# The third MLP bias is added as a slot's rows leave PSUM, and the last 512 queries of attention are summed in two banks

### Which function is being tuned?

```python
B, T, D, NH, HD, DR = 2, 1024, 128, 16, 8, 32
xn = layernorm(x)
# attention
c_kv = xn @ W_kv_down
scores = (q @ k.T + q_rope @ k_rope.T) / sqrt(HD + DR)      # causal
attn = softmax(scores) @ v @ W_o
# experts: E = 8, FF = 256, two per token
topv, topi = top_k(xn @ Wg.T, 2);  w = softmax(topv)
comb = sum over the two of one_hot(topi) * w                # token x expert
h = silu(xn @ W1[e].T + b1[e]) * (xn @ W2[e].T + b2[e])
eo[e] = h @ W3[e].T + b3[e]
ffn = sum over e of eo[e] * comb[:, e]
out = x + attn + ffn
```

### What does the change do?

b3 is passed as a 128 x 1024 array (every partition the same, 512 KB), loaded by the sync queue into memory that the q and k planes have left, and scaled once by ACT. DVE's eviction of a slot's rows becomes a sum with the slot expert's 128 columns of it, whose offset DVE reads from a table. The routing weights are neither multiplied out, transposed (L926) nor multiplied with b3 (L958). PV of a key tile is one run of columns, behind the second head's scores. The last 512 queries of the last group are summed in banks 7 and 3, 256 queries in each; each half is evicted, transposed, divided, transposed, projected, summed and stored by itself.

```diff
@@ -82,6 +82,7 @@
 OUT_AFTER = 3
+FINAL = ((0, 2), (2, 4))
 XIN = 4
...
@@ -125,7 +126,7 @@
-ACT_TAKES = ("turn", "aT", "cT")
+ACT_TAKES = ("turn", "aT")
...
@@ -185,21 +186,26 @@
             turned = want
-        if n == NG * NCOL - NCOL:
-            here += [("cT", B - 1, 0)]
-        if NG * NCOL - 5 <= n < NG * NCOL - 2:
-            here += [[("aT", B - 1, 0)], [("wo", B - 1, 0)], [("cT", B - 1, 1)]][n - (NG * NCOL - 5)]
+        if NG * NCOL - 5 <= n < NG * NCOL - 3:
+            here += [[("aT", B - 1, 0)], [("wo", B - 1, 0)]][n - (NG * NCOL - 5)]
         if g % GPB == 0 and g and 2 <= k < 6:
             b, c = g // GPB - 1, (k - 2) // 2
-            here += [("aT", b, c), ("cT", b, c)] if k % 2 == 0 else [("wo", b, c)]
+            here += [("aT", b, c)] if k % 2 == 0 else [("wo", b, c)]
...
         slots.append(here)
-    tail = [("oT", NG - 1, 1)] + [("aT", B - 1, 1), ("wo", B - 1, 1)]
+    early, late = (("oT", NG - 1, 1, *piece) for piece in FINAL)
+    tail = [early, ("aT", B - 1, 1, *FINAL[0]), late, ("wo", B - 1, 1, *FINAL[0]), ("aT", B - 1, 1, *FINAL[1]),
+            ("wo", B - 1, 1, *FINAL[1])]
     return first, slots, tail
...
+
+def tiles_of(item):
+
+    return item[3:] if len(item) == 5 else (0, TPC)
...
@@ -231,6 +237,8 @@
     def ring_bank(r):
+        if r >= len(ring_order) - len(tail):
+            return 2 if tiles_of(ring_order[r]) == FINAL[0] else 0
         return 2 * (r % 2) if r < wide_ring else 2
...
@@ -305,6 +310,7 @@
         planes1 = sb("planes1", [PART, 4, T], F16)
+        b3_all = planes1.rearrange("p k t -> p (k t)").bitcast(F32)[:, 0:E * D]
         with ExitStack() as scope:
...
@@ -377,8 +383,8 @@
         logit_done = sem("logit_done")
-        gate_ready, gap_ready, gexp_done, comb_ready = (
-            sem(n) for n in ("gate_ready", "gap_ready", "gexp_done", "comb_ready"))
+        gate_ready, gap_ready, gexp_done, b3_scaled = (
+            sem(n) for n in ("gate_ready", "gap_ready", "gexp_done", "b3_scaled"))
         sel_ready = sem("sel_ready")
...
@@ -419,6 +425,13 @@
+        def experts_of(engine, which, s, n):
+
+            _, values = nc.values_load_multi_w_load_instructions(
+                etab[0:1, which, bass.ds(s, n)], engines=[engine], min_val=0, max_val=(E - 1) * (FF, D)[which],
+                skip_runtime_bounds_check_because="DVE has clamped the expert to E - 1")
+            return values
+
...
@@ -483,11 +496,13 @@
             def store_out(b):
-                for c in range(CPB):
-                    n = b * CPB + c
-                    sp.wait_ge(*taken(ring_at["wo", b, c]))
-                    sp.wait_ge(mixed, TOPK * TPC * (n + 1))
-                    sp.dma_start(ov[n], acc[:, n * TPC:(n + 1) * TPC, :]).then_inc(out_sem, 16)
+                for item in ring_order:
+                    if item[0:2] == ("wo", b):
+                        n = b * CPB + item[2]
+                        t, z = tiles_of(item)
+                        sp.wait_ge(*taken(ring_at[item]))
+                        sp.wait_ge(mixed, TOPK * (TPC * n + z))
+                        sp.dma_start(ov[n][:, t:z], acc[:, n * TPC + t:n * TPC + z, :]).then_inc(out_sem, 16)
...
@@ -498,6 +513,8 @@
+            sp.wait_ge(qk_store[1], 16)
+            sp.dma_start(b3_all, b3).then_inc(ld_b3, 16)
             sp.wait_ge(v_ready, NC)
...
@@ -623,7 +640,6 @@
             act.dma_start(rope_c[:, :, :], rope).then_inc(ld_rope, 16)
-            act.dma_start(b3_sb[:, :], b3).then_inc(ld_b3, 16)
             for b in range(B):
...
@@ -688,10 +704,9 @@
                         ins = act.activation(two, bank(b0).bitcast(F16), ACT.Copy)
-                    elif item[0] == "aT":
-                        ins = act.activation(attn_t[:, item[2], :], bank(b0), ACT.Copy)
                     else:
-                        ins = act.activation(comb_t[:, :], bank(b0, p1=E), ACT.Copy)
+                        a, z = (PART * t for t in tiles_of(item))
+                        ins = act.activation(attn_t[:, item[2], a:z], bank(b0, a, z), ACT.Copy)
                     ins.then_inc(ring_act, 1)
...
@@ -700,6 +715,15 @@
+
+            def final_rows(piece):
+
+                t, z = FINAL[piece]
+                act.wait_ge(pv_done, NG * NCOL - TPC + z)
+                if piece == 0:
+                    act.wait_ge(ring_ready, ring_at["oT", NG - 2, 1] + 1)
+                act.activation(o_sb[:, 1, t * PART:z * PART], bank((7, 3)[piece], t * PART, z * PART), ACT.Copy
+                               ).then_inc(o_done, 1)
...
@@ -710,6 +734,8 @@
             act.wait_ge(gate_ready, 1)
+            act.wait_ge(ld_b3, 16)
+            act.activation(b3_all, b3_all, ACT.Copy, scale=A2).then_inc(b3_scaled, 1)
             u = 0
...
@@ -742,8 +768,10 @@
                                 output_rows(CPB * g - 1)
-            output_rows(CPB * NG - 1)
-            ring_results(tail)
+            final_rows(0)
+            ring_results(tail[:2])
+            final_rows(1)
+            ring_results(tail[2:])
...
@@ -881,7 +902,9 @@
                 b0 = ring_bank(r)
-                if r >= 2:
+                if r >= len(ring_order) - len(tail) + 2:
+                    pass
+                elif r >= 2:
                     pe.wait_ge(*taken(r - 2 if r < wide_ring else r - 1))
...
@@ -909,22 +932,16 @@
                     q = item[1] * CPB + item[2]
-                    pe.wait_ge(o_done, q + 1)
-                    for t in range(TPC):
+                    pe.wait_ge(o_done, q + 1 + (item[3:] == FINAL[1]))
+                    for t in range(*tiles_of(item)):
                         mm = pe.transpose(bank(b0, t * PART, (t + 1) * PART),
...
                 elif kind == "aT":
-                    _, b, c = item
-                    pe.wait_ge(*taken(ring_at["oT", GPB * (b + 1) - 1, c]))
-                    for t in range(TPC):
+                    _, b, c, *piece = item
+                    pe.wait_ge(*taken(ring_at[("oT", GPB * (b + 1) - 1, c, *piece)]))
+                    for t in range(*tiles_of(item)):
                         mm = pe.transpose(bank(b0, t * PART, (t + 1) * PART), attn[:, c * TPC + t, :],
                                           identf[:, :])
-                elif kind == "cT":
-                    _, b, c = item
-                    pe.wait_ge(comb_ready, 1)
-                    for t in range(TPC):
-                        mm = pe.transpose(bank(b0, t * PART, (t + 1) * PART, p1=E),
-                                          comb[:, b * KT + c * TPC + t, :], identf[:, :])
                 elif kind == "count":
...
@@ -948,41 +965,34 @@
                 else:
-                    _, b, c = item
-                    pe.wait_ge(*taken(ring_at["aT", b, c]))
-                    pe.wait_ge(*taken(ring_at["cT", b, c]))
-                    for t in range(TPC):
-                        tile = b * KT + c * TPC + t
-                        pe.matmul(bank(b0, t * PART, (t + 1) * PART), attn_t[:, c, t * PART:(t + 1) * PART],
-                                  w("wo"), start=True, stop=False)
-                        mm = pe.matmul(bank(b0, t * PART, (t + 1) * PART),
-                                       comb_t[:, t * PART:(t + 1) * PART], b3_sb[:, :],
-                                       start=False, stop=True)
+                    _, b, c, *piece = item
+                    pe.wait_ge(*taken(ring_at[("aT", b, c, *piece)]))
+                    for t in range(*tiles_of(item)):
+                        mm = pe.matmul(bank(b0, t * PART, (t + 1) * PART), attn_t[:, c, t * PART:(t + 1) * PART],
+                                       w("wo"), start=True, stop=True)
                 mm.then_inc(ring_ready, 1)
-            def prob_values(n, half):
+            def prob_values(n):
...
                 tile = KT * (g // GPB) + kt
-                tiles = (BANK - at) // PART
-
-                middle = at if kt == 0 else at + (tiles + 1) // 2 * PART
-                a, z = ((at, middle), (middle, BANK))[half]
-                if a == z:
-                    return
                 pe.wait_ge(exp_done, exps(n + 1))
...
                     pe.wait_ge(o_done, q)
-                for j in range(G4):
-                    mm = pe.matmul(bank(7, a, z, p0=32 * j, p1=32 * j + HD + 1),
-                                   v_aug[:, tile, G4 * (g % GPB) + j, :], probs[:, n % 3, j, a:z],
-                                   start=(kt == 0), stop=(kt == TPC * (c + 1) - 1))
-                if z == BANK:
-                    mm.then_inc(pv_done, 1)
+                pieces = [(7, at, BANK, TPC * (c + 1) - 1)]
+                if q == CPB * NG - 1:
+                    pieces = [(b, max(at, t * PART), z * PART, c * TPC + z - 1)
+                              for b, (t, z) in zip((7, 3), FINAL) if at < z * PART]
+                for b, a, z, end in pieces:
+                    for j in range(G4):
+                        mm = pe.matmul(bank(b, a, z, p0=32 * j, p1=32 * j + HD + 1),
```

(75 more changed lines are left out.)

### What did one profiled run look like?

One profiled execution on the slowest core, in us unless ns is written; L12 is line 12 of the kernel. 1 busy time (PEld: TensorE's weight loads), 2 busy tenths in 40 slices (PEclk: granted clock), 3 DMA queues, 4 the chain that ended last, 5 costly groups with the idle time before them and its releaser, 6 DMA issues.

```text
span 442.6 us, 8971 instructions
## 1 busy us (share of the span) xinstructions
PE 378.4 (85%) x3272; PEld 201.4 (46%) x3273; DVE 285.2 (64%) x597; ACT 242.3 (55%) x426; POOL 121.2 (27%) x149
## 2 busy tenths in 40 slices
PE   0998676868889989993998999989999999988886
PEld 0478232323433433441447888855534334333334
DVE  4786787878898777671664555564679878881010
ACT  1356092426656556772776344363666665767840
POOL 1100362001886850220020000017036537412020
PEclk9999769869999999996899999999999999999995
DMA  8959253710371183267110111229204801101000
GB/s 290 368 215 178 47 112 70 162 22 1 75 183 47 52 187 90 60 136 107 49 47 1 47 47 47 64 81 190 39 7 94 149 17 28 39 2 49 1 25 24
DMA packets 35995, 38.21 MB, mean 86 GB/s; under 512 B 3408, under 2 KB 27608, under 8 KB 35320
## 3 DMA queue, kind: packets, MB, share of 16 engines
q1 hardware_dynamic: 33608, 32.84, 30.8%
q0 software_dynamic: 2048, 4.20, 3.9%
q10 hardware_dynamic: 304, 0.70, 0.4%
HBM read 13.48 MB, written 11.67 MB: 57 GB/s over the span
## 4 chain that ended last, share of the span: by engine, by line
PE 58%; DVE 12%; DMA 9%; issue 8%; POOL 6%; SPq 3%; ACT 3%; DVEq 0%; POOLq 0%; ACTq 0%
PE ps L981 12%; PE ps L1032 9%; PE ps L891 5%; POOL xbuf L591 5%; PE ps L841 5%; DVE maxima L1332 4%; DVE maxima L1327 4%; PE ps L901 3%; PE ps L831 3%; PE ps L832 2%; PE ps L833 2%; PE ps L892 2%; DMA xin<-xbuf 2%; PE ps L958 2%; PE ps L956 2%
## 5 line engine op out<-in xcount | busy, mean ns | idle before, releaser
L732 ACT ACTIVATE probs<-ps 128x512 f32<-128x512 f32 (+1 forms) x304 | 166.4, 577 | 109.4 <-PE ps L1032 104.9
L1327 DVE TENSOR_REDUCE maxima<-ps 128x1 f32<-128x1024 f32 (+3 forms) x128 | 128.8, 1022 | 47.6 <-PE ps L894 46.1
L613 POOL TENSOR_SCALAR_AFFINE_SELECT probs<-probs 128x512 f32<-128x512 f32 x64 | 41.1, 643 | 240.2 <-ACT probs L732 237.3
L981 PE MATMUL ps<-probs,v_aug 128*9 128x256 f32 (+2 forms) x1280 | 90.8, 364 | 5.3 <-ACT o_sb L702 2.5
L1032 PE MATMUL ps<-stack_b 122*128 122x512 f16 (+3 forms) x288 | 79.8, 331 | 0.3 <-ACT probs L732 0.2
L1332 DVE TENSOR_REDUCE maxima<-ps 128x2 f32<-128x256 f32 (+1 forms) x64 | 50.8, 822 | 15.8 <-PE ps L903 15.5
L891 PE MATMUL ps<-stack_b 120*128 120x512 f16 x96 | 37.7, 392 | 10.2 <-DVE maxima L1327 9.8
L981 PEld LDWEIGHTS ps<-probs,v_aug 128*9 128x9 f32 x1280 | 20.7, 88 | 44.9 <-issue 24.0
L675 ACT ACTIVATE silu<-ps,b_e,scales 128x256 f32<-128x256 f32 x48 | 24.5, 560 | 29.7 <-PE ps L833 29.7
L1279 DVE SCALAR_TENSOR_TENSOR hid<-ps,b_t,silu 128x256 f32<-128x256 f32 x48 | 21.0, 480 | 28.8 <-PE ps L841 24.3
L1032 PEld LDWEIGHTS ps<-stack_b 122*128 122x128 f16 x288 | 24.7, 98 | 23.1 <-issue 8.1
(11 more groups left out here) (163 smaller groups left out, 464.9 us busy)
## 6 DMA issues: line engine op xcount, KB each, us to landing
stack_b<-rope_s SPq DMA_DIRECT2D x12, 512.0 KB
xbuf<-zeros SPq DMA_DIRECT2D x1, 3072.0 KB, 21.2
stack_b<-rope_s SPq DMA_DIRECT2D x12, 256.0 KB
xin<-xbuf SPq DMA_DIRECT2D x24, 128.0 KB, 2.4
ybuf<-xs SPq DMA_DIRECT2D x6, 512.0 KB, 3.2
raw<-w SPq DMA_DIRECT2D x2, 1024.0 KB, 8.9
qkbuf<-planes SPq DMA_DIRECT2D x2, 1024.0 KB, 5.4
stack_a<-rope_s SPq DMA_DIRECT2D x6, 256.0 KB, 6.3
```

The lines of the kernel that those rows point to most:

```text
L613: pool.affine_select(out=p, in_=p, compare_op=ALU.is_ge, fill=0.0, base=0, pattern=[[0, G4], [1, PART]], channel_multiplier=-1).then_inc(m ...
L732: act.activation(probs[:, n % 3, j0:j0 + heads, at:BANK], bank(sbank[u], 0, heads * width).rearrange("p (j n) -> p j n", j=heads), ACT.Exp ...
L981: mm = pe.matmul(bank(7, a, z, p0=32 * j, p1=32 * j + HD + 1), v_aug[:, tile, G4 * (g % GPB) + j, :], probs[:, n % 3, j, a:z], start=(kt = ...
L1327: ins = dve.tensor_reduce(maxima[:, g % 2, j, i:i + 1], ps[:, b0 * BANK:b0 * BANK + (i + 1) * PART], AX.X, ALU.max)
```

### How fast was the old version?

| | |
|---|---|
| time, median of 3 runs | 443.54 us (442.21 to 445.09) |
| profiled execution, its own time | 444.41 us |
| its span | 442.6 us |
| mean granted TensorE clock | 0.949 |
| PE busy | 378.4 us, 85% |
| DVE busy | 285.2 us, 64% |
| ACT busy | 242.3 us, 55% |

### Faster or slower?

| | before | after |
|---|---|---|
| time, median | 443.81 us (442.21 to 445.09) | 430.75 us (430.0 to 432.43) |
| runs | 4 | 4 |
| profiled execution, its own time | 444.41 us | 430.0 us |
| its span | 442.6 us | 428.2 us |
| mean granted clock | 0.949 | 0.948 |

What follows compares the result with a forecast made beforehand. PE was taken to bound the kernel where the change acts, with DVE's maxima sharing the bound before the experts. The terms 6 + 4.8 + 5.9 = 16.7 us led to a forecast of 427.5 us, range 422 to 434.

Steps and rivals of the forecast that it cites:

- b3's products: On PE: 7.0 us saved in the stream, counted as 6, plus 2.9 us for four L958 pairs at the end.
- PV in one run: PV on PE: 64 joins of two runs at 0.12 us each, 4.8 us counted, 3.4 of them after the experts.
- the wait: PV on PE: reaching the wait on bank 7's eviction one score block later was estimated to cost little extra.
- The end: After the last key tile: 2.9 us from four L958 pairs and about 3 us from overlapping halves, 5.9 us together.
- DVE and the expert loop: Expert loop: DVE's eviction becomes a sum with a looked-up offset, 24 times; cost put at 0 given DVE's idle time.
- The way to the other side: Expert loop: DVE 1.8 us a slot pair over its idle time adds 21.6 us, about 449; slower by over 1%, 0.02.
- b3's load and scaling at 0: ACT's scaling of b3 and the 512 KB load come while ACT idles, so they cost 0.
- The first half: Before the experts: 32 PV joins at less than half value, as DVE's maxima share the bound; 1.4 us.

Runs made afterwards that it cites:

- the kernel with one bank: The changed kernel with the last 512 queries summed in one bank and finished whole, as before the change; 430.76 us, ratio 0.9661.

### Why the prediction came out near, and which step was wrong

The time was forecast at 427.5 us (422 to 434) and came at 430.75; faster was the right side. (The forecast's terms add up to 16.7 us, which from the 443.54 us it started from gives 426.8, not 427.5.) The main cause of the 13.1 us is that b3's products left PE. With PV in one run and one end in both kernels, moving b3 from PE to DVE's eviction took the time from 444.86 to 430.76 us. In the old kernel PV in one run alone gave 0.8 us (ratio 0.9982, interval across 1), and finishing in halves left the ratio where it was (0.9661 without, 0.9674 with).

- **b3's products: right mechanism, too small a term.** The forecast had 7.0 us of PE time in the stream, counted as 6, and 2.9 at the end. The products stood in turns with the projection's, and each turn cost both: four projection tiles take 0.89 us alone and took 4 x 0.42 in turns. Counted so, 9.4 us of PE left the stream (12 x (0.41 + 0.42 - 0.22) + 4 x 0.53), and the end lost 3.7 us by b3 alone (13.3 to 9.6). Putting b3's four products behind the projection's four, with all eight still there, made the old kernel 6.4 us faster (438.86 against 445.22 us), so up to half of b3's price was the turns. The Trainium skill, in "TensorEngine Tiling (Array Packing)", section "Key Properties", states that changing the tiling mode drains TensorE; weights of 8 rows beside weights of 128 fit that, and the loads that start only about when the other kind's matmuls end (0.2 us behind the start of the last one) agree with it. No run here varied the number of rows, so that it is the mode that matters is not shown.
- **PV in one run: the joins were near, the wait was the step that failed.** The forecast had 64 joins at 0.12 us, 4.8 us counted (3.4 of them behind the experts), with "little extra for reaching the wait on bank 7's eviction one score block later". The series of matmuls has a fixed price of about 0.12 us at its start (256 columns 0.55 us, 512 columns 0.98). In two of a group's eight key tiles that were split the two runs already followed each other, and 256 and 128 columns took 0.77 us there against 0.76 joined; that leaves 6 a group. With the wait where it was, the stretches between evictions of bank 7 are indeed 0.7 us a group shorter than in the old kernel (22.02 for 22.73 us and 9.86 for 9.87), 2.9 us for the four groups behind the experts. The wait was misplaced: a run's first key tile had not been split. It stood whole behind the third head's scores, and went behind the second's, so PE came to the wait on bank 7 one block sooner, not later. The misread was of the old code's split: for the first key tile its first part is empty and the second is all of it. With that PV one head later and nothing else changed, the time was 422.06 us against 430.75 (ratios 0.9473 and 0.9674). Of these 8.7 us, 2.8 lie behind the experts, where the traces show the wait; where the others come from stays open. The old kernel with PV in one run carried the same early wait, and there the two cancelled: 0.8 us.
- **Splitting PV again does not price the joins.** The changed kernel with PV in two runs took 433.57 us (ratio 0.9738). Its stage behind the experts was 3.6 us longer, but its code waits for bank 7 and the mask two heads ahead of the first key tile's PV, and its stretches between evictions are 1.0 us a group longer than the old kernel's. So it measures a split with waits of its own and not the worth of the joins.
- **The end: right size.** 5.9 us forecast, 6.0 measured, 3.7 by b3 and 2.3 by the halves in the profiles; the clock has a share in both, as it stood at 0.50 under the old end and at 0.69 under the new. The times don't resolve the share of the halves.
- **DVE and the expert loop: right.** The sum with a looked-up offset takes 0.42 us as the copy did, and the stage 60.0 us instead of 59.9. The way to the other side, 1.8 us a pair of slots, did not happen.
- **b3's load and scaling at 0: right.** With the load after the scatters and the scaling behind the first two silu the time was 430.51 us.
- **The first half: 1.4 us forecast, 0.6 seen.** It is 168.2 us against 168.8 in the profiles, less than the 2 us by which two kernels with the same code there differ. The wait on bank 7 is in it as well.

The stage behind the experts adds up: 9.4 us by b3 and 2.9 by the joins make 12.3, and with the wait back in its place it is 12.0 us shorter than before (136.4 to 124.4). In the changed kernel the early wait took 2.8 of these back. So that the whole came within 3.3 us is in part luck, as two errors met: b3's products gave about 5 us more in the time than forecast (14.1 against 8.9), and the early wait, put at next to nothing, took back at least what the joins gave.

### What carries over to other kernels?

Before a matmul is costed by its own row, look at what stands beside it: two kinds of weights in turns can double both, and a few lines that put them in blocks bring that back without moving any work. When a piece of work that carries a wait changes its place, read from the trace which slot it had, including the case where a split leaves one part empty; moving it back by one block took 2% off the time here. And when an experiment is to undo a step, check that its waits go back too, and not only its matmuls. Compare stages that repeat to 0.1 us before those that spread by 2.

### What did the runs show of the hardware?

- Matmuls with 128-row and 8-row fp32 weights in turns took 0.42 us a tile each; in blocks of four tiles 0.22 to 0.27. Weight loads started behind the other kind's matmuls in turns, and ran beside the matmuls in blocks. Not every change of weights delays a load: in the changed kernel a load of 122-row fp16 weights started at 414.30 us, while the 128-row loads ahead of it still ran (413.52 to 414.38). Behind a block of 8-row loads, which ended at 315.07, such a load started at 315.20.
- In blocks, loads of 128 rows ran beside matmuls of 128 rows: 0.97 us of loads from 313.02, and 1.09 us of L955's matmuls from 313.09. The Trainium skill, in "TensorE: Matmul & The Clock Gate", section "The mechanism", lists that weight loads overlap with matmuls only when their row groups differ, and also says that a load for the background weight buffer is pulled ahead; these rows show an overlap at the same rows, so they agree with the second and not with the first, and the measurement decides.
- Two PV runs of 256 and 128 columns behind one another took 0.77 us, one of 384 took 0.76; with other work between them each starts with some 0.12 us of its own.
- The clock at the end differs between kernels whose work there is alike: 0.50 under the last products of before and of the kernel with one bank, 1.00 where b3's products stood in blocks. In the 5 us ahead of those products PE had been busy for 2.60 us in the old kernel and 2.54 with the blocks, so its busy time does not tell the two apart.
